# Graph network layer on eight cores: the layer norm's reciprocal root by GpSimd's pow in place of ScalarE's square root and VectorE's correction

**Trace summary.** The page is one execution under the profiler, slowest core; times in us unless marked ns, Lnnn a source line. Parts: engine busy times, 40 slices in busy tenths (PEclk is TensorE's granted clock), DMA queues, the critical chain, the costliest instruction groups (busy, mean ns, idle before and its releaser), DMA issues.

```text
span 246.1 us, 3885 instructions; the slowest of 8 cores (243.9 to 246.1 us)
## 1 busy us (share of the span) xinstructions
PE 239.6 (97%) x613; PEld 113.1 (46%) x613; DVE 235.0 (95%) x1318; ACT 233.8 (95%) x917; POOL 223.9 (91%) x77
## 2 busy tenths in 40 slices
PE   8999999999999999999999999999999999999982
PEld 5445444444444454544444445444444545444441
DVE  2999999999999989999999999999999999999993
ACT  5899999999999989999999999999999999999982
POOL 2999999999999999999999999999999999999010
PEclk9999999999999999999999999999999999999996
DMA  5999999999999999999999999999996699992000
GB/s 128 318 293 346 347 328 325 317 336 305 344 336 322 336 328 326 314 303 264 322 344 286 291 294 291 317 322 277 325 316 286 273 278 301 338 316 71 5 0 11
DMA packets 12475, 68.78 MB, mean 279 GB/s; under 512 B 2395, under 2 KB 3746, under 8 KB 4770
## 3 DMA queue, kind: packets, MB, share of 16 engines
q1 hardware_dynamic: 12450, 68.53, 86.8%
HBM read 68.26 MB, written 0.26 MB: 278 GB/s over the span
## 4 chain that ended last, share of the span: by engine, by line
PE 96%; DVE 2%; issue 1%; ACT 1%
PE z_ps L550 89%; PE z_ps L602 1%; PE node_bank L525 1%; DVE z_ps L463 1%; DVE prod L463 1%; PE node_bank L597 1%; PE node_bank L584 1%; PE node_bank L580 1%; PE node_bank L588 1%; PE node_bank L560 1%; PE act_bank L514 0%; ACT node L368 0%; PE z_ps L597 0%; PE act_bank L588 0%; PE act_bank L584 0%
## 5 line engine op out<-in xcount | busy, mean ns | idle before, releaser
L550 PE MATMUL z_ps<-y_ring,edge_sb 128*128 128x512 f32 x510 | 224.2, 597 | 0.0
L289 POOL TENSOR_TENSOR y_ring<-vu 128x2048 f32<-128x2048 f32 x56 | 200.2, 3611 | 0.0
L463 DVE SCALAR_TENSOR_TENSOR prod<-z_ps,neg_b_e,adj_wide 128x256 f32<-128x256 f32 x392 | 168.1, 479 | 2.2 <-issue 1.5
L550 PEld LDWEIGHTS z_ps<-y_ring,edge_sb 128*128 128x128 f32 x510 | 97.0, 192 | 115.4 <-issue 100.3
L328 ACT ACTIVATE y_ring<-y_ring 128x2048 f32<-128x2048 f32 x62 | 120.9, 1951 | 1.0 <-POOL y_ring L289 0.7
L338 ACT ACTIVATE prod<-prod 128x128 f32<-128x128 f32 x392 | 107.9, 364 | 2.2 <-DVE z_ps L463 1.1
L338 ACT ACTIVATION_READ_ACCUMULATOR prod<-prod 128x1 f32 x392 | 80.9, 225 | 0.0
L463 DVE SCALAR_TENSOR_TENSOR z_ps<-z_ps,neg_b_e,adj_wide 128x128 f32<-128x128 f32 x240 | 75.0, 355 | 0.0
L463 DVE DVE_READ_ACCUMULATOR z_ps<-z_ps,neg_b_e,adj_wide 128x1 f32 x240 | 33.9, 141 | 0.0
L463 DVE DVE_READ_ACCUMULATOR prod<-z_ps,neg_b_e,adj_wide 128x1 f32 x392 | 32.3, 83 | 0.0
L289 POOL TENSOR_TENSOR y_ring<-first_vu 128x2048 f32<-128x2048 f32 x6 | 21.4, 3613 | 4.2 <-ACT first_vu L386 4.2
(11 more groups left out here) (65 smaller groups left out, 45.4 us busy)
## 6 DMA issues: line engine op xcount, KB each, us to landing
adj_wide<-adj_t SPq DMA_DIRECT2D x40, 1024.0 KB, 32.8
adj_wide<-adj_rows SPq DMA_DIRECT2D x20, 1024.0 KB, 28.9
adj_wide<-adj_first SPq DMA_DIRECT2D x8, 512.0 KB, 9.9
adj_nat<-adj_n SPq DMA_DIRECT2D x3, 128.0 KB, 33.2
x_sb<-x_ones SPq DMA_DIRECT2D x3, 65.0 KB
out<-y_out SPq DMA_DIRECT2D x3, 64.0 KB, 33.6
node_sb<-node_pack SPq DMA_DIRECT2D x1, 161.0 KB, 28.6
adj_nat<-adj_n SPq DMA_DIRECT2D x2, 64.0 KB, 28.7
```

The costliest lines, as they stand in the source:

```text
L289: nc.gpsimd.tensor_tensor(y, each_v, each_u, ALU.add).then_inc(y_sum, 1)
L463: ins = nc.vector.scalar_tensor_tensor(out=prod[:, tile % P_RING, n:last + 1, :] if paired(tile, n) else e, in0=e, scalar=neg_b_e2[:], in1 ...
L550: nc.tensor.matmul(rows(z), w_e2, rows(y), start=True, stop=True).then_inc(z_ready, 1)
```

**Timings so far.**

| what | value |
|---|---|
| time, median of 3 executions | 247.91 us (247.84 to 248.03) |
| span of the profiled execution, slowest core | 246.1 us |
| spans of the eight cores | 243.9 to 246.1 us |
| TensorE (PE) busy | 239.6 us, 97% |
| VectorE (DVE) busy | 235.0 us, 95% |
| ScalarE (ACT) busy | 233.8 us, 95% |
| GpSimd (POOL) busy | 223.9 us, 91% |
| mean granted TensorE clock, by core | 0.990 to 0.996 of full |

**Computes.**

```python
def reference(x, adj, W_e1, b_e1, W_e2, b_e2, W_n1, b_n1, W_n2, b_n2, W_out, b_out):
    # x: (64, 128, 64), adj: (64, 128, 128), hidden size 128
    innode = broadcast_to(x[:, None, :, :], ...)
    outnode = broadcast_to(x[:, :, None, :], ...)
    e = relu(concatenate([innode, outnode], -1) @ W_e1 + b_e1)
    e = relu(e @ W_e2 + b_e2)                       # one row for each of 128*128 edges
    out = einsum('bij,bijh->bjh', adj, e)
    out = relu(out @ W_n1 + b_n1)
    out = relu(out @ W_n2 + b_n2)
    out = concatenate([x, out], -1) @ W_out + b_out
    y = x + out
    return (y - mean(y, -1)) / sqrt(var(y, -1) + 1e-5)   # over 64 features
```

**Change tried.** The mean square is turned into the variance plus epsilon by one instruction on GpSimd, and a second one there raises it to the power -0.5. ScalarE's square root, VectorE's first four steps and the square root that ScalarE ran once at the start on a dummy value are gone. Inside the kernel, GpSimd does this after its fourth pair of the graph after the group, and VectorE scales after the fourth tile of that graph (before: in the last two tiles of the graph before). Buffers and semaphores follow.

```diff
-ACT_BIAS, ACT_PREP, ACT_NODE, ACT_ROOT = (0, 6), (2, 1), (3, 5), 6
-DVE_NORM = (29, 30, 30, 31, 31)
+ACT_BIAS, ACT_PREP, ACT_NODE, ACT_SQUARE = (0, 6), (2, 1), (3, 5), 6
+POOL_POWER = 3
+DVE_NORM = 3
...
+            def power(g):
+                size = len(GROUPS[g])
+                pool.wait_ge(squared, g + 1)
+                if g:
+                    pool.wait_ge(normed, g)
+                nc.gpsimd.tensor_scalar(var[:, 0:size], total[:, 0:size], 1.0 / F, LN_EPS, ALU.mult, ALU.add
+                                        ).then_inc(var_set, 1)
+                pool.wait_ge(var_set, g + 1)
+                nc.gpsimd.tensor_tensor(rstd[:, 0:size], var[:, 0:size], minus_half[:, 0:size], ALU.pow
+                                        ).then_inc(rstd_set, 1)
...
                 nc.gpsimd.tensor_tensor(y, each_v, each_u, ALU.add).then_inc(y_sum, 1)
+                if b - 1 in ends and ends[b - 1] < LAST - 1 and p == POOL_POWER:
+                    power(ends[b - 1])
...
+            power(LAST - 1)
+            power(LAST)
 
         @block.scalar
         def _(act):
-            act.wait_ge(root_in_set, 1)
-            nc.scalar.activation(root_in[:], root_in[:], ACT.Sqrt)
...
-            def root(g):
+            def square(g):
...
                 ins.then_inc(squared, 1)
-                act.wait_ge(squared, g + 1)
-                act.wait_ge(eps_set, 1)
-                nc.scalar.activation(std2(g)[:, 0:size], total[:, 0:size], ACT.Sqrt, bias=quarter_eps[:],
-                                     scale=0.25 / F).then_inc(root_done, 1)
...
-            def norm(g, step):
-                size = len(GROUPS[g])
-                if step == 0:
-                    dve.wait_ge(squared, g + 1)
-                    for k in range(size):
-                        ins = nc.vector.tensor_scalar(var4[:, k:k + 1], total[:, k:k + 1], 0.25 / F, 0.25 * LN_EPS,
-                                                      ALU.mult, ALU.add)
-                if step == 1:
-                    dve.wait_ge(root_done, g + 1)
-                    ins = nc.vector.reciprocal(inv2[:, 0:size], std2(g)[:, 0:size])
-                if step == 2:
-                    dve.wait_ge(norm_step, NORM * g + 2)
-                    for k in range(size):
-                        ins = nc.vector.scalar_tensor_tensor(
-                            out=std[:, k:k + 1], in0=var4[:, k:k + 1], scalar=inv2[:, k:k + 1],
-                            in1=std2(g)[:, k:k + 1], op0=ALU.mult, op1=ALU.add)
-                if step == 3:
-                    dve.wait_ge(norm_step, NORM * g + 3)
-                    ins = nc.vector.reciprocal(rstd[:, 0:size], std[:, 0:size])
-                if step == 4:
-                    dve.wait_ge(norm_step, NORM * g + 4)
-                    if g >= 2:
-                        dve.wait_ge(stored[g % 2], DMA * (g // 2))
-                    for k in range(size):
-                        ins = nc.vector.tensor_scalar(y_out[:, g % 2, k, :], dev_ps(g)[:, k * F:(k + 1) * F],
-                                                      rstd[:, k:k + 1], None, ALU.mult)
-                ins.then_inc(norm_step, 1)
+            def norm(g):
+                dve.wait_ge(rstd_set, g + 1)
+                if g >= 2:
+                    dve.wait_ge(stored[g % 2], DMA * (g // 2))
+                for k in range(len(GROUPS[g])):
+                    ins = nc.vector.tensor_scalar(y_out[:, g % 2, k, :], dev_ps(g)[:, k * F:(k + 1) * F],
+                                                  rstd[:, k:k + 1], None, ALU.mult)
+                ins.then_inc(normed, 1)
...
-                        for step, at in enumerate(DVE_NORM):
-                            if b in ends and ends[b] < LAST - 1 and at == 2 * t + half:
-                                norm(ends[b], step)
-            for g in (LAST - 1, LAST):
-                for step in range(NORM):
-                    norm(g, step)
+                    if b - 1 in ends and ends[b - 1] < LAST - 1 and t == DVE_NORM:
+                        norm(ends[b - 1])
+            norm(LAST - 1)
+            norm(LAST)
...
                 if part > 1:
-                    pe.wait_ge(norm_step, NORM * (part - 1))
+                    pe.wait_ge(normed, part - 1)
```

More of the change, by code:

```diff
@@ L94, in build_gnn @@
         total = sb("total", [N, 2])
-        var4 = sb("var4", [N, 2])
-        inv2 = sb("inv2", [N, 2])
-        std = sb("std", [N, 2])
+        var = sb("var", [N, 2])
         rstd = sb("rstd", [N, 2])
-        quarter_eps = sb("quarter_eps", [N, 1])
+        minus_half = sb("minus_half", [N, 2])
         y_out = sb("y_out", [N, 2, 2, F])
-        root_in = sb("root_in", [N, 1])
         zeros = sb("zeros", [H, 2 * N], BF16)
@@ L117, in build_gnn @@
         x0_in = sem("x0_in")
-        root_in_set = sem("root_in_set")
         zeros_set = sem("zeros_set")
-        eps_set = sem("eps_set")
+        half_set = sem("half_set")
         tile_in = [sem(f"tile_in_{t}") for t in range(FIRST_TILES)]
@@ L143, in build_gnn @@
         squared = sem("squared")
-        root_done = sem("root_done")
-        norm_step = sem("norm_step")
+        var_set = sem("var_set")
+        rstd_set = sem("rstd_set")
+        normed = sem("normed")
         stored = [sem(f"stored_{s}") for s in range(2)]
-        NORM = len(DVE_NORM)
         LAST = len(GROUPS) - 1
@@ L189, in dev_ps @@
             return node_bank[:, 2 * N:2 * N + 2 * F]
[L191 to L194, removed]
         def freed(tile, half):
@@ L237, in store @@
                 first, size = GROUPS[g][0], len(GROUPS[g])
-                sp.wait_ge(norm_step, NORM * (g + 1))
+                sp.wait_ge(normed, g + 1)
                 sp.dma_start(out[first:first + size].rearrange("b n f -> n b f"), y_out[:, g % 2, 0:size, :]
@@ L274, in rest @@
                 ins.then_inc(rest_set, 1)
+            def power(g):
[8 more added lines that the diff above has]
+                                        ).then_inc(rstd_set, 1)
+            nc.gpsimd.memset(minus_half[:], -0.5).then_inc(half_set, 1)
+            pool.wait_ge(half_set, 1)
             for pair in range(FIRST_Y // 2, PAIRS * B):
@@ L374, in root @@
                 if g:
-                    act.wait_ge(norm_step, NORM * g)
+                    act.wait_ge(var_set, g)
                 for k in range(size):
@@ L401, in _ @@
                         node_relu(ends[b], ACT_NODE.index(p))
-                    if b in ends and p == ACT_ROOT and ends[b] < LAST - 1:
-                        root(ends[b])
+                    if b in ends and p == ACT_SQUARE and ends[b] < LAST - 1:
+                        square(ends[b])
                     if (b, p) in ACT_VU:
@@ L416, in _ @@
             node_relu(LAST, 0)
-            root(LAST - 1)
+            square(LAST - 1)
             node_relu(LAST, 1)
-            root(LAST)
+            square(LAST)
         @block.vector
@@ L423, in _ @@
             nc.vector.memset(zeros[:], 0.0).then_inc(zeros_set, 1)
-            nc.vector.memset(root_in[:], 1.0).then_inc(root_in_set, 1)
-            nc.vector.memset(quarter_eps[:], 0.25 * LN_EPS).then_inc(eps_set, 1)
             dve.wait_ge(first_saved, 1)
@@ L573, in node_product @@
                     elif g < LAST:
-                        pe.wait_ge(norm_step, NORM * g)
+                        pe.wait_ge(normed, g)
                     else:
```

**Forecast.** TensorE was taken to bound the kernel nearly everywhere, with a serial norm in the tail. A tail gain of 0.35 us less 0.1 to 0.2 us of TensorE waits saved about 0.2 us: 247.7 us, between 246.9 and 248.7 us.

**Effect.** About level: a run takes 0.36% more time than it did.

The changed kernel took 248.64 us (median), the kernel before 247.91 us, each from 11 runs. The ratio is 1.0036 with a 95% interval of 1.0021 to 1.0051: slower by about 0.9 us. One of the changed kernel's runs took 297.46 us, in a slower state in which runs of the kernel before are found too, and all ratios here compare fast runs alone, so that they differ a little from those of the medians (0.73 us here). The profiled execution took 248.52 us, with a span of 246.7 us on its slowest core; its eight cores lie between 245.8 and 246.7 us, where those of the kernel before lay between 243.9 and 246.1 us. So the cores that used to be done early moved most.

A forecast was written before the change was run, and what follows sets the result against it.

The forecast's parts named there:

- the side that had a chance of 0.25: Whole kernel: slower by over 0.2%, chance 0.25, against 0.42 for within 0.2% and 0.33 for faster by over 0.2%.
- TensorE as the limit, ScalarE's and VectorE's savings worth nothing: Three groups inside the kernel: TensorE sets the pace, so removing ScalarE and VectorE work there buys almost nothing.
- TensorE's wait for the scaling: Node-input product behind VectorE's fourth tile: scalings end at 102.45 us against 102.37, so about 0.1 us in two groups.
- GpSimd's added work "absorbed": Inside the kernel: about 0.6 us more GpSimd work per group, hidden by 2.3 us of slack at graph 3's fourth pair.
- The tail, forecast to save 0.35 us: Last graph's serial norm: 0.98 us from sum of squares to scaling becomes 0.65 us, with 0.3 us for the pow.
- The way to the other side that was named: A pow of 1.5 us or more: tail loses 0.9 us, GpSimd's slack shrinks, time 248.8 us; no separate chance given.

**Why the prediction was wrong.**

The forecast was 247.7 us, no change most likely, with the saving of the tail a little larger than a stall of 0.1 us. It came out 248.64 us against 247.91, slower by 0.36% (0.21 to 0.51%). That is just inside the range of 246.9 to 248.7 us that was given, but on the side that had a chance of 0.25, and by steps that the forecast had priced at 0.1 us or at nothing.

- **The main cause.** The two things that the change does to the three groups inside the kernel each cost most of the loss when done alone, and they don't add, since the end is the later of two orders, TensorE's own with its waits and GpSimd's with its additions. (1) The scaling stands behind VectorE's fourth tile of the next graph, and TensorE's node-input product waits for it: the weight load sat idle 1.09 us in place of 0.24 in graph 3 and 0.90 in place of 0.24 in graph 5, which leaves TensorE 0.87 us late. With these waits kept and GpSimd's inner work left out the kernel took 251.15 us against 250.31 on the same chip (+0.84), ratio 1.0039. (2) GpSimd gets 1.05 us per group in an order of additions that has no gap, 3.15 us in all. With this work alone added to the old kernel it took 248.42 us against 247.90 (+0.52); with twice of it, on the other chip, 251.44 us, all cores within 0.4 us. In the changed kernel's own profile TensorE's waits set the end on three cores, the slowest among them, and GpSimd's order on the others. Taking away the waits alone, by scaling one tile earlier, gave back 0.15 us (248.49 us), which is not clear of the noise. With neither, the pow in the tail alone, the ratio was 1.0003 (0.9985 to 1.0020).
- **TensorE as the limit, ScalarE's and VectorE's savings worth nothing: right for the kernel before, incomplete for the changed one.** VectorE's work fell by 2.3 us and ScalarE's by 0.8 us, and the kernel got slower. But TensorE's lead over GpSimd's order was only 1.0 to 3.1 us, by core, and after the change GpSimd's order was the later one on five of the eight cores. VectorE's saving did shorten the new wait: with VectorE's four steps kept and only the scaling moved, the first wait was 1.55 to 2.16 us in place of 1.09 on most cores, and the time 250.26 us.
- **TensorE's wait for the scaling, forecast at 0.1 us in each of two groups: this step failed.** It cost 0.53 and 0.34 us. It was reasoned that VectorE's fourth tile of graph 3 ended at 101.87 us, so that two scalings would be done at 102.45, just behind TensorE's 102.37. The row at 101.87 is that tile's start: a tile is five products, three wide and two narrow, and the fifth one ran at 103.36 us. In the changed kernel VectorE, with four of its steps gone, was earlier and began the scaling at 102.64 us; scaling and hand-over took it to 103.23. Even a VectorE that starts each tile as soon as TensorE's product allows ends this one at about 102.3 us (in the kernel before, within a run of tiles, it starts a tile no less than 1.6 us after TensorE's first load for it, and a tile takes it 1.76 us; TensorE's first load for this one came at 98.94 us, and 98.94 + 1.6 + 1.76 is 102.3), an estimate from those rows that leaves the scaling late in any case.
- **GpSimd's added work "absorbed": this step failed.** The slack was read at one pair of graph 3 on the slowest core, 2.3 us, and set against one group's 0.6 us. But the work is never won back, as GpSimd works without a gap up to its last addition: three groups sum up, each is 1.05 us and not 0.6, and the sum of 3.15 us meets the slack at the end. Where GpSimd set the pace, TensorE's last output product began 21.8 us after the start of GpSimd's last three additions. In the kernel before it began 24.9 us after it on the slowest core (241.93 against 217.05) and 22.8 to 24.5 us on the others. So the slack was 3.1 us at most and 1.0 us at least, and 3.15 us of work went against it; with this work alone all cores came up to one floor, 0.52 us above the old time.
- **The tail, forecast to save 0.35 us: the mechanism was right, the term was mis-sized.** The pow took 0.56 us, not 0.3; the hand-over into GpSimd from the end of the squares was 0.08 us, and the two later ones 0.09 and 0.03. From the end of the squares to the scaling, 0.98 us became 0.95.
- **The way to the other side that was named, a pow of 1.5 us or more, did not happen.** The pow took 0.56 us, and that the time named for this way, 248.8 us, is near the measured one is chance. It was named for the wrong quantity: not the pow's own length in the tail, but the sum of small work in an engine that already runs without gaps.
- **What the spans of single cores hide.** The slowest core's span rose by 0.6 us, where TensorE was 0.87 us late: in the kernel before, TensorE's granted clock was 0.50 of full (1.2 GHz) on that core from 242 to 244 us, after waits for VectorE and ScalarE, and from the start of its last output product to that of the squares it took 0.72 us; on the slowest core after the change the clock was 1.00 there and the same stretch 0.47 us. 0.87 less 0.25 less 0.03 is 0.59.

**What to carry to other kernels.**

Where four engines are 91 to 97% busy, there are several limits at nearly one height: undoing one cause may show nothing because the next stands right behind it, so try each cause alone and both away before you name one. Small work moved to an engine with an unbroken order is paid once per use and summed to the end, so set the sum against the slack at the end on every core, the earliest one too. And before a wait is placed behind "the fourth tile", find that tile's last row by counting its instructions: VectorE started this tile 2.9 us after TensorE's first load for it in the kernel before, and 1.9 us after it in the changed one, more than the whole gain looked for.

**What the runs showed of the hardware that was not expected.**

- GpSimd's pow on 128 partitions took 0.56 us for one column and 0.70 to 0.72 us for two, the multiply-add 0.19 us for either. So a column of pow adds about 0.14 us to about 0.42 us that are there once (from two sizes only). The Trainium skill, "GPSIMD Engine Reference", section "Instruction dispatch", says that inside the microcode's kernel for tensor_tensor there is an ordinary for-loop; the pow's step from one column to two is in line with it. The same section tells of about 6 us that the first call to a freshly loaded kernel pays. The first pow of the program shows nothing like it: it took 0.72 us, at 98.77 us, 0.09 us behind the multiply-add before it. Whether a pow counts as such a first call, when additions have run before, no run here shows.
- Two dependent instructions of 0.19 and 0.72 us held GpSimd's order for about 1.05 us.
- The dummy square root was not needed to get ScalarE's table in early: with it the table load began at 0.74 us, and after it was taken out, in the changed kernel, which has no square root at all, still at 0.72 us. It took 1.28 us, so it ended at 2.00 us, 2.36 us ahead of the first use at 4.36 us. The Trainium skill, "ScalarE: Activation LUTs", section "What ACT_TABLE_LOAD costs", has about 1283 ns for it; the trace agrees.
- Cores of one execution of the kernel before began their first node-input product between 20.6 and 22.7 us and ended within 2.2 us of each other. With GpSimd as the limit they all ended within 0.4 or 0.5 us: the narrow spread of the spans was itself a sign that another engine had taken over.
- TensorE's granted clock fell from 1.00 to 0.50 (1.2 GHz) near the end on every core, at 240.9 to 245.1 us in the changed kernel. On the one core where it fell ahead of the second node product, TensorE's last output product began 0.38 us later than either order accounts for.
